# Local attention: the mask added by TensorE, the exponential taken per head from PSUM, q rotated before it is normalised

**Profile.** One profiled execution on the slowest core, in us unless ns is written; L12 is line 12 of the kernel. 1 busy time (PEld: TensorE's weight loads), 2 busy tenths in 40 slices (PEclk: granted clock), 3 DMA queues, 4 the chain that ended last, 5 costly groups with the idle time before them and its releaser, 6 DMA issues. The chain is left out here.

```text
span 4314.7 us, 104858 instructions
## 1 busy us (share of the span) xinstructions
PE 2980.2 (69%) x40290; PEld 1939.3 (45%) x40291; DVE 3529.9 (82%) x5516; ACT 2523.0 (58%) x4151; POOL 1190.9 (28%) x598
## 2 busy tenths in 40 slices
PE   4466666666666666777777777777777777777777
PEld 2244444444444444454445444544454445444544
DVE  5988888888888886888688868886888688858885
ACT  4988999898999994344444433444344434443443
POOL 0000000000000002544355435443544354435441
PEclk7556555555555556888888888888888988888888
DMA  0000000000000001211122112111211121112121
GB/s 24 4 7 6 7 7 8 7 6 7 6 8 8 6 4 51 48 44 44 50 47 46 42 48 48 44 43 47 50 43 45 48 49 43 44 47 50 42 46 57
DMA packets 92719, 138.24 MB, mean 32 GB/s; under 512 B 32672, under 2 KB 34976, under 8 KB 91168
## 3 DMA queue, kind: packets, MB, share of 16 engines
q1 hardware_dynamic: 92448, 134.54, 13.1%
HBM read 23.27 MB, written 1.05 MB: 6 GB/s over the span
## 5 line engine op out<-in xcount | busy, mean ns | idle before, releaser
L422 ACT ACTIVATE junk_act<-scores,points 128x1024 bf16<-128x1024 f32 x512 | 580.6, 1139 | 5.4 <-DVE points L499 5.4
L1180 PE MATMUL ps<-w_qkv,x_tile 128*128 128x512 f32 x384 | 271.2, 804 | 424.7 <-ACT ctx_bt L1354 424.5
L370 PE MATMUL ps<-q_stack,k_stack 72*128 72x128 bf16 x2048 | 426.5, 296 | 188.6 <-ACT exps_t_a L437 187.8
L1120 POOL TENSOR_TENSOR qk_cos<-qk_normed,rotary_scaled 128x1024 f32<-128x1024 f32 x96 | 226.4, 2358 | 1032.0 <-DVE qk_normed L1491 1032.0
L357 PE MATMUL ps<-k_stack,q_stack 72*128 72x512 bf16 x512 | 239.7, 581 | 320.3 <-DMA k_stack<-k_parts 162.5
L1173 PE MATMUL ps<-w_qkv,x_tile 128*128 128x512 f32 x768 | 410.1, 665 | 65.7 <-DVE qk_normed L1491 33.6
L656 POOL COPY v_head<-v_a 128x64 f32<-128x64 f32 x32 | 7.5, 236 | 1593.0 <-PE ps L385 1566.0
L372 PE MATMUL ps<-minus_ident,drops 128*128 128x128 bf16 x2048 | 432.3, 299 | 0.0
L370 PEld LDWEIGHTS ps<-q_stack,k_stack 72*128 72x128 bf16 x2048 | 288.1, 142 | 273.8 <-issue 232.9
L1378 ACT ACTIVATE exps_b<-sims 128x1024 f32<-128x1024 f32 x96 | 101.4, 1056 | 525.0 <-DVE sims L1523 525.0
L1354 ACT ACTIVATE ctx_bt<-ps 128x512 f32<-128x512 f32 x192 | 112.8, 588 | 451.3 <-PE ps L1188 451.1
(11 more groups left out here) (199 smaller groups left out, 7201.4 us busy)
## 6 DMA issues: line engine op xcount, KB each, us to landing
v_windows<-v_tok SPq DMA_DIRECT2D x1536, 64.0 KB
w_qkv<-b_wqkv SPq DMA_DIRECT2D x7, 1536.0 KB, 6.7
q_stack<-q_parts SPq DMA_DIRECT2D x288, 16.0 KB
k_stack<-k_parts SPq DMA_DIRECT2D x288, 16.0 KB
w_o<-b_wo SPq DMA_DIRECT2D x7, 512.0 KB, 3.5
w<-b_w SPq DMA_DIRECT2D x7, 341.0 KB, 3.1
w<-b_w SPq DMA_DIRECT2D x7, 192.0 KB, 3.0
x<-x_t SPq DMA_DIRECT2D x1, 1024.0 KB, 4.8
```

The lines of the kernel that those rows point to most:

```text
L370: nc.tensor.matmul(out, ks[:, n % SLOTS, P * c:P * (c + 1)], qs[:, n % SLOTS, P * j:P * (j + 1)], start=True, stop=False)
L422: nc.scalar.activation(junk_a[:, j % 2, :], S[:, g, j, :], ACT.Sign, bias=at, accum_out=cnt[:, g, k, j:j + 1]).then_inc(s_ct, 1)
L1180: nc.tensor.matmul(ring(i), xst[:, p1, :], w_qkv[:, QK + BANK * i:QK + BANK * (i + 1)], start=True, stop=True).then_inc(s_v, 1)
```

**Old kernel.**

| what | value |
|---|---|
| median of 3 runs | 4313.93 us (4313.36 to 4317.9) |
| profiled execution | 4316.49 us, span 4314.7 us, mean granted clock 0.745 |
| busy over the span | DVE 82%, PE 69%, ACT 58%, POOL 28% |
| DVE minimum with the mask, L1518 | 116.3 us, 96 times, 1.21 us each |
| DVE maximum, L1521 | 117.1 us, 96 times, 1.22 us each |
| DVE subtraction of the maximum, L1523 | 205.3 us, 96 times, 2.14 us each |
| DVE row sum, L1531 | 117.1 us, 96 times, 1.22 us each |
| DVE sum of squares, L1470 | 219.2 us, 96 times, 2.28 us each |
| DVE rotated halves added, L1510 | 201.4 us, 96 times, 2.10 us each |
| ACT exponential, L1378 | 101.4 us, 96 times, 1.06 us each; idle before it 525.0 us, waiting for L1523 |
| POOL cosine product of q, L1120 | 226.4 us, 96 times, 2.36 us each |

**Computes.**

```python
def attn_layer(x, Wqkv, qs, ksc, Wo):            # x: (2, 1024, 128), 16 heads of 64
    q, k, v = heads(x @ Wqkv)
    q, k = l2norm(q) * qs, l2norm(k) * ksc
    q = q * cos * scale + rotate_half(q) * sin * scale
    k = k * cos / scale + rotate_half(k) * sin / scale
    # windows of 32 queries; each sees its own and the window before
    mask = (it < jb) | (it > jb + 32) | (jb == -1)
    sim = einsum('bhwie,bhwje->bhwij', bq, bk2) * 8.0
    sim = where(mask, -finfo.max, sim)
    return merge(softmax(sim) @ bv2) @ Wo
for i in range(6):
    x = attn_layer(shift_tokens(x), ...) + x
    x = ffn_layer(shift_tokens(x), ...) + x
```

**Patch.**

- The mask is no longer a minimum on VectorE. Two bf16 matmuls with the identity write 0 or -2^60 into banks 6 and 7, and the matmuls of the scores accumulate on them.
- q is rotated as it comes from the projection, from PSUM, and is not normalised; VectorE does its cosine product too, which GpSimd did. The factor 8 / |q| becomes the `scale` of the exponential, and the negative maximum times it the `bias`.
- The exponential is one ScalarE instruction for each head (16 of 128x64) and reads PSUM; `accum_out` gives the row sum. The subtraction, the row sum and the buffer `sims` are gone from VectorE.
- VectorE rotates q of tile t+2 directly after the maximum of tile t, before the norms; ScalarE takes the q and k squares of tile t+2 out before both halves of v.
- The halo copy of k multiplies by 0 in the first tile of a batch row and by 1 elsewhere.

```diff
@@ PE
                 def scores(l, t, p):
...
                     pe.wait_ge(s_co, n + 1)
+                    for r in range(2):
+                        nc.tensor.matmul(ps[:, BANK * (6 + r):BANK * (7 + r)], ident_b[:],
+                                         unseen[:, ds(t % QT, 1), :].to_broadcast([P, PAIRS, 2 * WIN]),
+                                         start=True, stop=False, skip_group_check=True)
                     pe.wait_ge(s_c, emptied(l, TK_, t, 1))
...
@@ ACT
-                def exps(l, t):
+                def exps(l, t, p):
                     act.wait_ge(s_sub, TILES * l + t + 1)
-                    nc.scalar.activation(pe_[:].rearrange("p (c r) e -> p r c e", r=2),
-                                         sm[:].rearrange("p (r c) e -> p r c e", r=2), ACT.Exp,
-                                         scale=QK_SCALE).then_inc(s_e, 1)
+                    act.sem_inc(M["passed"], 1)
+                    for h in range(BH):
+                        at = BANK * (6 + h % 2) + 2 * WIN * (h // 2)
+                        ins = nc.scalar.activation(pe_[:, h, :], ps[:, at:at + 2 * WIN], ACT.Exp, bias=less[:, h:h + 1],
+                                                   scale=rq[:, p, h:h + 1], accum_out=sumb[:, h:h + 1])
+                    ins.then_inc(s_e, 1)
...
                     if within(t + 2):
                         squares(l, t + 2, 0)
-                    exps(l, t)
+                    exps(l, t, p)
                     if within(t - 1):
                         turned_out(l, t - 1, CT_, lambda c: ct[:, c, :], (1,))
                     if within(t + 2):
-                        v_out(l, t + 2, p, (0,))
                         squares(l, t + 2, 1)
-                        v_out(l, t + 2, p, (1,))
+                        v_out(l, t + 2, p)
@@ DVE
                 def rotated_q(l, t1):
...
+                    q = ps[:, 0:2 * BANK].rearrange("p (h e) -> p h e", e=BD)
+                    dve.wait_ge(s_sq, 2 * n + 1)
+                    st.did(V.tensor_tensor(rc[:, 0:BH, :], q, rot_l[:, 0, ds(t1 % QT, 1), :].to_broadcast([P, BH, BD]),
+                                           ALU.mult))
...
-                            rs[:, 0:BH, H2 * a:H2 * (a + 1)], qk[:, 0:BH, H2 * (1 - a):H2 * (2 - a)],
+                            rs[:, 0:BH, H2 * a:H2 * (a + 1)], q[:, :, H2 * (1 - a):H2 * (2 - a)],
...
-                def softmax(l, t):
+                def row_max(l, t, p):
...
-                    V.tensor_tensor(sm[:], ps[:, BANK * 6:BANK * 8].rearrange("p (h e) -> p h e", e=2 * WIN),
-                                    mask[:, ds(t % QT, 1), :].to_broadcast([P, BH, 2 * WIN]), ALU.min).then_inc(s_min, 1)
-                    dve.wait_ge(s_min, n + 1)
-                    st.did(V.tensor_reduce(mxb[:], sm[:], AX.X, ALU.max))
+                    st.did(V.tensor_reduce(by_bank(mxb[:]),
+                                           ps[:, BANK * 6:BANK * 8].rearrange("p (r c e) -> p r c e", r=2, e=2 * WIN),
+                                           AX.X, ALU.max))
                     st.wait()
-                    V.tensor_tensor(sm[:], sm[:], mxb[:].unsqueeze(2).to_broadcast([P, BH, 2 * WIN]),
-                                    ALU.subtract).then_inc(s_sub, 1)
+                    V.scalar_tensor_tensor(out=less[:], in0=mxb[:], scalar=-1.0, in1=rq[:, p, :],
+                                           op0=ALU.mult, op1=ALU.mult).then_inc(s_sub, 1)
...
                     dve.wait_ge(s_e, n + 2)
-                    st.did(V.tensor_reduce(sumb[:], pe_[:], AX.X, ALU.add))
-                    st.wait()
                     st.did(V.reciprocal(rsum[:], sumb[:]))
...
                 def period(l, t, p):
-                    softmax(l, t)
+                    row_max(l, t, p)
+                    if within(t + 2):
+                        rotated_q(l, t + 2)
                     row_sums(l, t)
                     if within(t + 2):
-                        norms(l, t + 2)
-                        normed(l, t + 2, 0)
+                        norms(l, t + 2, p)
...
                     context(l, t)
                     if within(t + 2):
-                        normed(l, t + 2, 1)
+                        normed_k(l, t + 2)
                     if within(t - 1):
                         added(l, t - 1)
-                    if within(t + 2):
-                        rotated_q(l, t + 2)
```

More of the change, by code:

```diff
@@ L42 @@
 LANE = 32
+UNSEEN = -2.0 ** 60
 NEVER_ZERO = 2.0 ** -6
@@ L906, in local_transformer @@
         mask = sb("masks", [P, QT, 2 * WIN])
+        unseen = sb("masks_added", [P, QT, 2 * WIN], BF16)
+        ident_b = sb("ident_bf16", [P, P], BF16)
         xst = sb("x_tile", [P, 2, P])
@@ L916, in local_transformer @@
         v2 = sb("v_windows", [P, 2, 4, 512])
-        sm = sb("sims", [P, BH, 2 * WIN])
+        inside = sb("has_window_before", [P, QT])
+        rq = sb("rnorm_q_scaled", [P, 2, BH])
+        less = sb("less_max", [P, BH])
         pe_ = sb("exps_b", [P, BH, 2 * WIN])
@@ L940, in local_transformer @@
         s_qn = sem("b_qk_normed")
-        s_cos = sem("b_cos_ready")
         s_r = sem("b_q_rotated")
@@ L948, in local_transformer @@
         s_s = sem("b_scores")
-        s_min = sem("b_masked")
         s_sub = sem("b_less_max")
+        s_un = sem("b_masks_added_ready")
         s_e = sem("b_exps")
@@ L1002, in local_transformer @@
         H2 = BD // 2
+        N_STEPS, S_STEPS = 3 + 13 + 1, 2
         def layers(eng, section):
@@ L1116, in rotated_k @@
                     n = TILES * l + t1
[L1117 to L1121, removed]
                     pool.wait_ge(s_qn, 2 * n + 4)
@@ L1197, in turn_k, with windows @@
                     turn(l, t, TK_, lambda c: rs[:, BH + 2 * c:BH + 2 * c + 2, :], halves)
-                def windows(left, right, heads=range(BH)):
+                def windows(left, right, heads=range(BH), start=True):
                     for h in heads:
@@ L1205, in windows @@
                             mm = nc.tensor.matmul(ps[WIN * w:WIN * (w + 1), at:at + 64], left(half, h // 2, w),
-                                                  right(half, h // 2, w), start=True, stop=True)
+                                                  right(half, h // 2, w), start=start, stop=True,
+                                                  skip_group_check=not start)
                     return mm
@@ L1215, in scores @@
                     windows(lambda half, c, w: q_t[half, c, WIN * w:WIN * (w + 1)],
-                            lambda half, c, w: k_t[half, p, c, WIN * w:WIN * (w + 2)]).then_inc(s_s, 1)
+                            lambda half, c, w: k_t[half, p, c, WIN * w:WIN * (w + 2)], start=False).then_inc(s_s, 1)
                 def probs_v(l, t, p, *between):
                     n = TILES * l + t
-                    pe.wait_ge(s_min, n + 1)
                     pe.wait_ge(s_v2[p], 128 * (n - p) + 256 + V2_CREDIT)
@@ L1294, in epilogue @@
                     project_out(l, TILES - 1, (CT_, TILES - 1))
+                pe.wait_ge(s_un, 2)
                 def section(l):
@@ L1350, in halo @@
                         act.wait_ge(s_c, emptied(l, TK_, t - 1, 1))
-                    nc.scalar.copy(k_t[:, p, :, 0:WIN], k_t[:, 1 - p, :, P:P + WIN]).then_inc(s_halo, 1)
+                    act.sem_inc(M["passed"], 1)
+                    nc.scalar.activation(k_t[:, p, :, 0:WIN], k_t[:, 1 - p, :, P:P + WIN], ACT.Identity,
+                                         scale=inside[:, ds(t % QT, 1)]).then_inc(s_halo, 1)
                 def out_of_ring(i, dst):
@@ L1356, in squares @@
                 def squares(l, t, i):
-                    act.wait_ge(s_q, 2 * (TILES * l + t) + i + 1)
+                    n = TILES * l + t
+                    if i == 0 and not (isinstance(t, int) and t == 0):
+                        act.wait_ge(s_1, N_STEPS * n - N_STEPS + 4)
+                        act.sem_inc(M["passed"], 1)
+                    act.wait_ge(s_q, 2 * n + i + 1)
                     nc.scalar.activation(sq[:, BH * i:BH * (i + 1), :], ps[:, 2 * BANK * i:2 * BANK * (i + 1)],
@@ L1458, in _ @@
                 act.wait_ge(s_const, 3)
+                act.wait_ge(s_un, 4)
                 layers(act, section)
@@ L1462, in _, with norms @@
             def _(dve):
-                N_STEPS, S_STEPS = 13 + 2, 3
-                def norms(l, t1):
+                def norms(l, t1, p1):
                     n = TILES * l + t1
                     st = Steps(dve, s_1, N_STEPS * n)
+                    st.n = 3
                     dve.wait_ge(s_sq, 2 * n + 2)
@@ L1483, in norms, with normed_k @@
                         st.wait()
+                    st.did(V.tensor_scalar(rq[:, p1, :], yr[:, 0:BH], QK_SCALE, None, ALU.mult))
+                    assert st.n == N_STEPS, st.n
+                def normed_k(l, t1):
+                    n = TILES * l + t1
                     if not (isinstance(t1, int) and t1 == 0):
-                        dve.wait_ge(s_cos, n)
```

(41 more changed lines are left out.)

**Estimate beforehand.** With VectorE relieved, a TensorE-ScalarE loop of 21.4 us a tile was to bound: 84 full tiles save about 92 us, layers' last two tiles give back about 15, layer starts even; -75 us, so 4240 us, range 4140 to 4340.

**After the run.** The kernel now needs 11.9% more time.

| | before | after |
|---|---|---|
| median | 4315.58 us (4 runs) | 4829.39 us (4 runs, 4820.47 to 4841.17) |
| ratio | | 1.1192, 95% interval 1.1166 to 1.1219 |
| span of the profiled execution | 4314.7 us | 4839.1 us |
| busy: DVE, ACT, PE, POOL | 82%, 58%, 69%, 28% | 59%, 63%, 65%, 16% |

The kernel became 12% slower. VectorE did lose its work: 3529.9 us busy before, 2835.9 us after, in a longer span.

The account below looks back on a forecast made before the run.

Parts of the forecast that it names:

- 16.4 us around the exponentials: Attention loop outside the exponentials: 6.67 us from scores start through q squares, 10.43 to next scores; a neighbour gave 5.5, 10.2.
- 0.5 for the mask matmuls: Attention loop: the two mask matmuls before the scores add about 0.5 us a tile.
- VectorE no longer bounds: Attention stage: VectorE, which set the pace at 22.50 us a tile, falls to some 15 us.
- A sine half from PSUM: Rotation on VectorE: each half, 1.84 us for 512 from SBUF, should cost about 0.7 from PSUM.
- A loop through TensorE and ScalarE takes over: Attention stage, scores to scores: this loop sets the pace at 21.4 us a tile, 1.1 less than before.
- The sixteen exponentials at 0.28 us each, 4.5 us in all: ScalarE in the attention loop: 1.13 us less 960 elements leaves about 0.2, perhaps 0.4; at 0.28, 4.5 us.
- The strongest way to the other side: Small exponentials cost 0.4 us each, 6.4 a tile; loop 23.3 us, kernel near 4395 us; chance of slower 0.23.
- the tile it started from: Attention stage before the change: one 128-token tile takes 22.50 us, scores start to scores start, VectorE almost without gap.
- the start of a layer: Beginning of each layer, outside the full tiles: taken as about even, neither saving nor loss.

**Why the prediction was wrong.**

**The main cause was left out of the sum.** The forecast was 4240 us, some 75 below the kernel before; the kernel went from 4315.58 to 4829.39 us. Of the 589 us by which the forecast missed, 505.8 are a wait that VectorE's new program order put into the loop that sets the pace. The change rotates q of tile t+2 before the norms and the context of tile t. The rotation writes a single buffer that TensorE must first have transposed for tile t+1, and that transpose stands behind the exponentials. VectorE then idles 10.45 us in a tile, does the norms (5 us) only afterwards, and takes the context out 5.15 us after it is ready; the next scores wait for that. With a second buffer for the rotated q and nothing else changed the kernel took 4323.57 us, 505.8 us less.

The step that failed is the stretch behind the exponentials. The forecast added up the loop from scores to scores, 21.4 us: 16.4 us around the exponentials, taken over from two tiles of the old trace (in one of them 10.43 us from the end of the exponential to the next scores), 0.5 for the mask matmuls and 4.5 for the exponentials. In the tile of the change that was read, the stretch from the end of the exponentials to the next scores was 16.00 us (2624.44 to 2640.44), with the second buffer 11.60 us (2632.92 to 2644.52); both hold the mask matmuls. The prediction listed the time VectorE saves and never checked, in the new order, what each instruction waits for. The diff moved the rotation in front of the row sums and left the wait for the transpose in it. In front of the sine halves VectorE was idle 6.4 us in all before and 938.9 us after: a wait that was harmless at the end of the period was not so in its middle. The Trainium skill, "PSUM — Partial Sum Buffer", section "Engine vs sequencer instructions", says that the queues of ScalarE, VectorE and GpSimd are strict FIFO; the trace agrees, with the norms and the context queued behind an instruction that waited 10.45 us.

**For the slowdown itself the exponentials weigh as much.** With one exponential of 1,024 elements in place of the sixteen (it leaves out the norm of q, the subtraction of the maximum and the row sums), and the single buffer kept, the kernel took 4252.14 us, 577.3 less than the change. With both edits it took 3770.17, 1059.2 less. So the two costs add: the kernel took 4252.14 us with the wait alone, 4323.57 with the sixteen exponentials alone, and only both together made it slower than before by more than 0.3%. But the forecast had 4.5 of the exponentials' 6.1 us in its sum, and nothing of the wait.

**VectorE no longer bounds: right.** It was to fall to some 15 us a tile, and one tile showed 12.68 us busy in 28.15. A sine half from PSUM was forecast at 0.7 and took 0.69 us.

**A loop through TensorE and ScalarE takes over: right only without the wait.** It was put at 21.4 us. In the change the loop ran through VectorE's wait and norms as well, and the 84 full tiles took 29.3 us in the mean. With the second buffer they took 23.2; the forecast's sum with 6.1 us of exponentials gives 23.0.

**The sixteen exponentials at 0.28 us each, 4.5 us in all: mis-sized.** They took 0.38 us each, 6.14 us in all. The forecast started from 1.13 us for 1,024 elements with an accumulator, said that taking off 960 elements leaves about 0.2, and chose 0.28 between that and 0.4. It took off too much, 0.93 us. The trace of the kernel before has ScalarE instructions of 512 and of 1,024 elements:

```profile
2621.38 0.60 ACT L1354 ACTIVATE ctx_bt<-ps 128x512 f32<-128x512 f32 x1 [5.80 <-PE ps L1188]
2621.87 1.02 ACT L1358 ACTIVATE squares<-ps 128x1024 f32<-128x1024 f32 x1
```

By these two, 960 elements are worth 0.79 us, an estimate, and 0.34 is left. Without the accumulator the exponentials took 0.29 us each (4.64 us), and with two buffers this lowered the kernel from 4323.57 to 4148.82 us; the read-out of the accumulator is 0.09 of the 0.38 us. The Trainium skill, "ScalarE: Activation LUTs", section "What ACT_TABLE_LOAD costs", prices a ScalarE instruction at 186 ns, plus 93 ns for each of scale and bias taken per partition, plus 0.833 ns for each element; for 64 elements that makes an estimate of 0.425 us, of which it lets 0.09 overlap with the next, so 0.33 from start to start. The trace of the change agrees on the duration, 425 ns in the mean; from start to start the kernel without the accumulator shows more overlap, 0.29 us.

**The strongest way to the other side named this term, not the cause.** It was small exponentials of 0.4 us and 4395 us in all. The exponentials came close to that (0.38 us), but the kernel with that cost alone, with the wait for the buffer taken away, took 4323.57 us, even with before within 0.24%. The forecast's sum with 6.1 us in place of 4.5 would give 4240 + 96 x 1.6, about 4394 us; so its other terms were some 70 us too high. Part of that is the tile it started from, 22.50 us, where the mean of the 84 is 22.9. Part is the start of a layer, which it took as about even: from the last maximum of a layer to the first of the next, the kernel with the second buffer took 85.4 us in place of 92.7.

**The cost of idleness on TensorE was not in the sum.** In the change TensorE was granted 0.50, the level of 1.2 GHz, over the mask matmuls and the scores, after 4.76 us idle in front of them, and needed 3.03 us; with the second buffer it was granted 1.00 and needed 2.31. The mask matmuls, put at 0.5 us without a row, took 0.97 us there to the start of the scores, and 0.53 with the second buffer. With one large exponential in place of sixteen the v projection behind it fell from 820 to 628 ns. This is most of why each of the two cost 6.0 us a tile (505.8 us over 84 tiles, 577.3 over 96) and not the 4.7 and 5.1 us that their own waits and instructions take in the timeline.

**What to carry to other kernels.**

When a change reorders an engine's program, list for each moved instruction what it waits for and what is queued behind it; removing busy time says nothing until that is done. A wait on a single buffer that cost nothing at the end of a period can hold up the whole loop from its middle, and a second buffer (here one that the change itself had freed) took back 505.8 us, almost all of the 513.8 by which the kernel had become slower. Leaving the rotation at the end of the period was not run. Before one large ScalarE instruction is split into many small ones, price a small one with its accumulator read-out, 0.38 us here, and not the large one divided.

**What the runs showed of the hardware that was not expected.**

VectorE operations with two inputs from SBUF were seen to wait for GpSimd's current instruction. The tiny product of the maximum and the scale (128x16, two SBUF inputs) took from 174 to 2241 ns in the changed kernel. In the kernel with the second buffer one of them lasted 2.17 us and ended with a GpSimd operation:

```profile
2622.73 2.35 POOL L1134 TENSOR_TENSOR qk_sin<-qk_sin,qk_cos 128x1024 f32<-128x1024 f32 x1
2622.94 2.17 DVE L1538 SCALAR_TENSOR_TENSOR less_max<-max_b,rnorm_q_scaled 128x16 f32<-128x16 f32 x1
```

One ends at 2625.08, the other at 2625.11. The same shows in what the change moved: the sum of the two rotated halves on VectorE (128x1024, both inputs from SBUF) took 2.10 us before, beside GpSimd's rotation of k, and 1.225 us after, when GpSimd was idle. So part of what VectorE spent before was waiting that its busy time hides. The sine halves fell from 1.84 to 0.69 us as one input moved to PSUM; the sum fell with both still in SBUF. No run separates what the PSUM input and what the quieter GpSimd did for the sine halves. The Trainium skill, "SBUF — State Buffer", section "SBUF: two separate sides", describes an exclusive lock for a whole instruction, between a VectorE operation with two SBUF inputs and a GpSimd operation that reads SBUF; the trace agrees, with the two ends 0.03 us apart.

With the second buffer and the one large exponential together a tile took 16.68 us, and TensorE was granted 1.00 through the whole of it, against 0.86 over the 28.15 us tile of the change and 0.77 over the 22.50 us tile of the kernel before. TensorE's busy time in these tiles was 15.64, 17.89 and 18.03 us: the tile of the kernel before was busy for a larger share than that of the change, and had the lower clock, so these rows give no simple order.
